# FP4 network: the gate product moves from GpSimd to VectorE, between the operations of the quantization

**Profile.** The page is one execution under the profiler, slowest core; times in us unless marked ns, Lnnn a source line. Parts: engine busy times, 40 slices in busy tenths (PEclk is TensorE's granted clock), DMA queues, the critical chain, the costliest instruction groups (busy, mean ns, idle before and its releaser), DMA issues. The chain is left out here.

```text
span 1548.4 us, 24488 instructions
## 1 busy us (share of the span) xinstructions
PE 1218.7 (79%) x6747; PEld 851.8 (55%) x6747; DVE 1161.7 (75%) x3195; ACT 831.8 (54%) x1477; POOL 166.5 (11%) x279
## 2 busy tenths in 40 slices
PE   3888888888775999999999887678898887614586
PEld 2455555555463777778777643445455554402465
DVE  6666666666468677777777768598989998696997
ACT  3555555555443988889888766643344442013232
POOL 0000000000013000000000055100000000001562
PEclk9999999999755999999999989879999998855887
DMA  5000000000000211111111000000000000000000
GB/s 189 2 1 0 0 0 0 0 0 0 1 1 3 63 48 41 47 46 43 44 45 44 25 1 1 1 1 0 0 0 0 0 0 0 0 15 0 7 20 27
DMA packets 21850, 27.61 MB, mean 18 GB/s; under 512 B 1665, under 2 KB 11378, under 8 KB 21810
## 3 DMA queue, kind: packets, MB, share of 16 engines
q1 hardware_dynamic: 21810, 27.13, 5.6%
HBM read 24.90 MB, written 2.23 MB: 18 GB/s over the span
## 5 line engine op out<-in xcount | busy, mean ns | idle before, releaser
L1078 DVE TENSOR_TENSOR ffn_hl<-ffnw_w1n,ffn_hh 128x512 fp32r<-128x512 f32 x256 | 172.0, 690 | 96.0 <-ACT ffn_hh L1060 90.6
L604 ACT ACTIVATE att_prob<-bank 128x384 f32<-128x384 f32 x256 | 111.6, 488 | 169.2 <-PE bank L430 169.2
L1054 ACT ACTIVATE ffnw_w1n<-bank,ffn_b1T 128x512 f32<-128x512 f32 x256 | 176.5, 689 | 27.7 <-PE bank L1020 17.0
L679 DVE TENSOR_REDUCE att_mx<-bank 128x3 f32<-128x384 f32 x256 | 130.2, 552 | 70.7 <-PE bank L416 70.7
L1060 ACT ACTIVATE ffn_hh<-ffnw_w1n 128x512 fp32r<-128x512 f32 x256 | 162.0, 633 | 8.1
L1455 PE MATMUL bank<-delta_mkq,const 128*128 128x256 f32 x256 | 121.1, 641 | 13.2 <-DVE delta_corr L1537 13.2
L1502 ACT ACTIVATE delta_kq<-bank 128x512 f32<-128x512 f32 x128 | 119.0, 1061 | 5.7 <-PE bank L1447 5.5
L1447 PE MATMUL bank<-xnT,delta_sel 128*128 (+1 forms) x256 | 74.1, 454 | 53.0 <-ACT delta_kq L1502 53.0
L1568 DVE TENSOR_TENSOR delta_mkq<-delta_state,delta_kq 128x512 f32<-128x512 f32 x128 | 82.5, 686 | 38.9 <-PE bank L1458 27.2
L1018 PE MATMUL bank<-ffn_xh,ffn_w1h 128*128 (+1 forms) x256 | 101.6, 397 | 2.3 <-DVE ffnw_w2n L1119 2.3
L1028 PE MATMUL bank<-ffn_hh,ffn_w2h 128*128 128x512 f32 x256 | 101.3, 396 | 0.7 <-DVE ffn_hl L1078 0.7
(11 more groups left out here) (249 smaller groups left out, 2831.6 us busy)
## 6 DMA issues: line engine op xcount, KB each, us to landing
ffnw_w2n<-gates SPq DMA_DIRECT2D x64, 256.0 KB, 3.1
x<-in_L_attn_x SPq DMA_DIRECT2D x4, 512.0 KB, 5.9
ffnw_w2n<-in_L_ffn_w SPq DMA_DIRECT2D x1, 2048.0 KB
out_x<-x SPq DMA_DIRECT2D x8, 256.0 KB, 2.2
const<-in_const SPq DMA_DIRECT2D x1, 912.0 KB
fp_wdn<-in_L_ffn_w_down SPq DMA_DIRECT2D x1, 176.0 KB, 3.0
gates<-ffn_gT SPq DMA_DIRECT2D x8, 16.0 KB
fp_wgn<-in_L_ffn_w_gate SPq DMA_DIRECT2D x2, 64.0 KB, 1.8
```

The source lines that it names most:

```text
L604: act.activation(prob[:, g % 2, r, :], bank[A_BANK + r][:, 0:3 * P], ACT.Exp).then_inc(p_ready, 1)
L679: dve.tensor_reduce(mx[:, :, g * R + r], bank[A_BANK + r][:, 0:3 * P].rearrange("p (k j) -> p k j", k=3), AX.X, ALU.max).then_inc(max_done, 1)
L1054: act.activation(hid[:, n % 4, :], bank[n % 4][:, :], ACT.Gelu_apprx_tanh, bias=b1T[:, n:n + 1]).then_inc(hid_ready, 1)
L1078: dve.tensor_tensor(hl[:, n % 4, :], hid[:, n % 4, :], hh[:, n % 4, :].bitcast(F32), ALU.subtract).then_inc(hl_ready, 1)
```

**Starting point.**

- median of 3 runs: 1555.39 us (1551.43 to 1555.79)
- the profiled execution: its own time, its span: 1550.2 us, 1548.4 us
- VectorE busy over the span: 1161.7 us (75%)
- TensorE busy over the span: 1218.7 us (79%)
- stretch from the first matmul of the FP4 loop to the end of the span: 1419.5 to 1548.4 us
- GpSimd's gate products (L1809): 53.0 us in 32 instructions
- GpSimd's copies of `xs` (L1803) inside the loop: 8.5 us in 6 instructions

**Computes.**

```python
def fp4_quant_dequant(x):                      # blocks of BLOCK = 16 along the last dim
    xb = x.reshape(shape[:-1] + (shape[-1] // BLOCK, BLOCK))
    scale = jnp.maximum(jnp.max(jnp.abs(xb), axis=-1, keepdims=True) / 6.0, 1e-12)
    q = _GRID[jnp.searchsorted(_MID, jnp.abs(xb / scale))] * jnp.sign(xb / scale) * scale
    return q.reshape(shape)

def fp4_linear(x, w):
    return jnp.einsum('bsk,nk->bsn', fp4_quant_dequant(x), fp4_quant_dequant(w))

gate = fp4_linear(x, w_gate)                   # 128 -> 352
y = fp4_linear(x, w_up)                        # 128 -> 352
h = silu(gate) * y
return fp4_linear(h, w_down)                   # 352 -> 128; added to x
```

**Patch.** VectorE takes the product `hid = up * silu`, reading the up projection from its PSUM bank; the tile `up` and ScalarE's copy into it are gone. The four products of block n + 1 stand between the operations of the quantization of block n, at four places. TensorE's projection into a pair of banks waits for the product that read them (`h_ready`), and the first product of a block waits until the transposes of the block two before have read that buffer of `hid`. GpSimd keeps the copies of `xs`.

```diff
-            def quantize(dve, v, data, n):
+            def quantize(dve, v, data, n, between=lambda k: None):
 ...
                 v.step(dve.tensor_reduce(top, blocks, AX.X, ALU.max, apply_absolute_value=True))
+                between(0)
                 v.step(dve.tensor_scalar(top, top, 1.0 / 6.0, 1e-12, ALU.mult, ALU.max))
                 v.step(dve.reciprocal(inv, top))
                 v.step(dve.scalar_tensor_tensor(out=q3, in0=blocks, scalar=1.0 - 2.0 ** -22, in1=wide(inv),
                                                 op0=ALU.mult, op1=ALU.mult))
+                between(1)
                 v.step(dve.tensor_scalar(qt[:, 0:n].bitcast(I32), qx[:, 0:n].bitcast(I32), 0x7F800000, None,
                                          ALU.bitwise_and))
                 v.step(dve.tensor_scalar(qp[:, 0:n], qt[:, 0:n], 1.0, None, ALU.max))
+                between(2)
 ...
                 v.step(dve.scalar_tensor_tensor(out=qx[:, 0:n], in0=qp[:, 0:n], scalar=-1.5 * 2.0 ** 22,
                                                 in1=qt[:, 0:n], op0=ALU.mult, op1=ALU.add))
+                between(3)
                 return dve.tensor_tensor(blocks, q3, wide(top), ALU.mult)
 ...
-                                pe.wait_ge(gu_ready, n * 4 + (k - 1))
+                                pe.wait_ge(h_ready, n * 4 + (k - 1))
 ...
-                            act.activation(silu[:, k, :], bank[2 * (k % 2)][:, 0:INTER], ACT.Silu)
-                            act.activation(up[:, k, :], bank[2 * (k % 2) + 1][:, 0:INTER],
-                                           ACT.Identity).then_inc(gu_ready, 1)
+                            act.activation(silu[:, k, :], bank[2 * (k % 2)][:, 0:INTER],
+                                           ACT.Silu).then_inc(gu_ready, 1)
 ...
-                    def gate(n, par):
-
-                        for k in range(4):
-                            pool.wait_ge(gu_ready, n * 4 + (k + 1))
-                            pool.tensor_tensor(hid[:, par, k, :], silu[:, k, :], up[:, k, :], ALU.mult).then_inc(h_ready, 1)
-
                     def phase(n, par):
-                        gate(n, par)
                         fetch(n + 1, 1 - par)
 ...
-                    def quantized(n, par):
+                    def gate(n, par, k):
+                        dve.wait_ge(gu_ready, n * 4 + (k + 1))
+                        if k == 0 and not known(n, 0, 1):
+                            dve.wait_ge(t_full, n * 3 - 3)
+                        dve.tensor_tensor(hid[:, par, k, :], bank[2 * (k % 2) + 1][:, 0:INTER], silu[:, k, :],
+                                          ALU.mult).then_inc(h_ready, 1)
+
+                    def quantized(n, par, more=True):
                         dve.wait_ge(h_ready, n * 4 + 4)
-                        quantize(dve, v, hid[:, par, :, :].rearrange("p k n -> p (k n)"), 4 * INTER).then_inc(q_ready, 1)
+                        quantize(dve, v, hid[:, par, :, :].rearrange("p k n -> p (k n)"), 4 * INTER,
+                                 (lambda k: gate(n + 1, 1 - par, k)) if more else (lambda k: None)).then_inc(q_ready, 1)
 ...
+                    for k in range(4):
+                        gate(0, 0, k)
                     quantized(0, 0)
 ...
-                    quantized(NI - 1, 1)
+                    quantized(NI - 1, 1, False)
```

More of the change, by code:

```diff
@@ L1702, in build @@
             silu = sbq("silu", [P, 4, INTER])
-            up = sbq("up", [P, 4, INTER])
             spare = sbq("spare", [P, 3])
@@ L1816, in _ @@
                     fetch(1, 1)
-                    gate(0, 0)
                     blocks(pool, phase)
-                    gate(NI - 1, 1)
                 @block.vector
```

**Predicted.** VectorE was taken to bound the FP4 loop: 13.7 us of work plus 3.0 to 3.5 us stall makes 16.7 to 17.2 us a period, some 3 us over 14.03, times six: 18 us on 1555.4, 1573 us, range 1563 to 1584.

**Effect.** Change in run time: +0.99%.

| | before | after |
|---|---|---|
| median | 1552.03 us (12 runs, 1547.91 to 1556.01) | 1566.81 us (12 runs, 1560.12 to 1573.19) |
| ratio, 95% interval | | 1.0099 [1.0083, 1.0116] |
| span of the profiled execution | 1548.4 us | 1563.3 us |
| VectorE busy over the span | 1161.7 us | 1161.5 us |
| from the end of block 0's quantization to the end of block 6's | 83.28 us, 13.88 a period | 98.60 us, 16.43 a period |

The change made the kernel 1% slower. VectorE's busy time is the same to 0.2 us: the products that came are as long as the stretching that went. All the difference between the two profiled executions lies in the six periods of the loop's middle: 15.3 us more there, 0.5 us less ahead of them, nothing behind them.

What follows compares the result with a forecast made beforehand.

Steps and rivals of the forecast that it cites:

- The direction: Whole kernel: slower by over 0.3%, chance 0.90; within 0.3% 0.06, faster by over 0.3% 0.04.
- the mechanism: FP4 loop: the first product waits for its block's first Silu, stalling VectorE some 3 us a block in six blocks.
- GpSimd's products stretched VectorE's operations by 2.4 us a block: Quantization on VectorE: some 0.6 us on each of four stretched operations taken away, 2.4 us a block.
- VectorE's own products would cost nearly as much, 2.1 us a block: VectorE in the FP4 loop: four added products out of PSUM, 0.52 us each, 2.1 us a block.
- the first product would start 5.0 to 5.9 us after the closing operation: Behind the maximum's reduction: Silu readiness delays the first product, while VectorE is done by 2.1 to 2.3 us.
- Stalls of 3.0 to 3.5 us: VectorE ahead of each first product: 3.0 to 3.5 us added to the period in six blocks.
- 14.03 us, one period: FP4 loop before: time between two closing operations, 1483.38 to 1497.41, with VectorE hardly idle.
- 13.7 were forecast: FP4 loop after: the period by VectorE's work alone, about 13.7 us, nearly as before.
- TensorE, with longer gaps, would rather run later than earlier: TensorE's transposes and projection: longer gaps make it later rather than earlier; no size given.
- Its way to no slowdown: TensorE transposes and projects so early that the first product never waits: six times -0.3 us, 1553 us; within 0.3% 0.06.

**Why the prediction was right.**

The kernel became 1.0% slower (1552.03 to 1566.81 us) because VectorE's first product of a block stands right behind the maximum's reduction, some 3 us before the Silu that it multiplies can exist: six stalls of 17.6 us in all in the profiled execution, one in each of the six periods between the closing operations (the last of the quantization) of the first and the seventh block. With the four products moved behind operations that end when their Silus are ready, and nothing else changed, the kernel took 1550.21 us, 0.9991 of before, with an interval of 0.9973 to 1.0009. That is shown, not argued.

- The forecast was 1573 us, 18 us slower than the 1555.39 us then known; measured were 15 us. The direction, the mechanism and the range held.
- It said that GpSimd's products stretched VectorE's operations by 2.4 us a block. Confirmed, a little smaller: the kernel before with its product left out had a period of 11.78 us against 13.88, 2.1 us less.
- It said that VectorE's own products would cost nearly as much, 2.1 us a block. Confirmed: with the stall gone the period was 13.8 us, 2.0 us over the 11.78. Each product took 0.525 us, but the operation behind it began 0.44 us after the product's start.
- It said that the first product would start 5.0 to 5.9 us after the closing operation, as the Silu's times of before read. Measured: 5.74, 5.14, 3.55, 5.24, 5.24 and 5.13 us. Stalls of 3.0 to 3.5 us were forecast; the average was 2.9. The one short stall, 1.42 us, is in the period in which TensorE transposed and projected at a granted clock of 1.00.
- It took 14.03 us, one period, for the kernel before; the six periods were 13.88 on the average and 16.43 after, 15.3 us in all. Beside the stall the period held 13.5 us where 13.7 were forecast. The forecast also started from the median of three runs, 1555.39 us, and the twelve runs gave 1552.03.
- It said that TensorE, with longer gaps, would rather run later than earlier. It did not: from the closing operation to the first Silu's start the six periods took 2.96 to 5.15 us after, 4.41 on the average, and 3.05 to 5.42 us before, 4.45 on the average. The stall comes from the product's place, not from a later TensorE.
- Its way to no slowdown, TensorE so early that the first product never waits, does not exist at this place: with 20 transposes added behind each contraction, so that TensorE's idle time was filled, the clock was 1.00 ahead of five of the six first products, and each still waited 1.43 us; that kernel took 1556.45 us, 1.0034 of before. The other half of the stall was the lower clock. It had been there before too, with a granted clock of 0.50 to 0.65 in five of the same six stretches, but VectorE did not need the Silu so soon.

TensorE stood idle for 3.7 us ahead of the transposes in each of the last five of the six periods of the kernel after, and four of them had a granted clock near 0.6 in the stretch that followed; with the gap filled to 1.5 us or less the stretch ran at 1.00, 2.4 GHz, in all five. In the kernel before, too, the one stretch at 1.00 followed the shortest idle time, 1.49 us. The Trainium skill, "TensorE: Matmul & The Clock Gate", section "What's actually happening", says that "the default state is throttled, and activity releases the throttle"; the run with the added transposes agrees, with 1.00 against 0.62. Why the one period ran at 1.00 behind the same idle time isn't shown.

**What to carry to other kernels.**

Before an operation is put into another engine's chain, read from the trace when its input can be ready after the event that starts the period (here the end of the quantization's closing operation), and give it the place in the chain that is reached then: VectorE reached the place 2.1 us after that event and the input came 3 us later, which cost 1%; the place that it reached at 5.7 us cost nothing. Moving work from a hidden engine to the one that bounds gains only what its contention cost, here 2.1 us a block, less what it costs there, 2.0 us. An engine's low clock or late order is free only as long as nobody waits for it.

**What the runs showed of the hardware.**

How much GpSimd stretches VectorE depends on what stands between VectorE's operations. In the kernel before, with GpSimd's products running side by side with a row of VectorE's operations on SBUF, each VectorE operation grew by 0.61 us (1.62 to 2.23, 0.89 to 1.50) and GpSimd's products grew from 0.93 us to 1.82 to 2.08 us on the average where four ran in a row. In the kernel with the four products moved, with GpSimd multiplying four tiles of the same size a block beside VectorE's products out of PSUM, VectorE lost 0.2 us a period. The rows show where: the product itself and a multiplication beside it took their usual 0.52 and 0.77 us, while an operation with no product in front of it, started 0.02 us behind a multiplication, took 1.50 us in place of 0.89.

```profile
1421.32 0.52 DVE L1835 TENSOR_TENSOR fp_hid<-bank,fp_silu 128x352 f32<-128x352 f32 x1 [3.73 <-ACT fp_silu L1780]
1421.36 0.77 POOL L1813 TENSOR_TENSOR fp_side<-fp_side 128x352 f32<-128x352 f32 x1 [2.46 <-ACT fp_silu L1780]
...
1472.67 0.77 POOL L1813 TENSOR_TENSOR fp_side<-fp_side 128x352 f32<-128x352 f32 x1 [4.31 <-ACT fp_silu L1780]
1472.69 1.50 DVE L1653 TENSOR_SCALAR fp_qt<-fp_qx 128x1408 int32<-128x1408 int32 x1
```

Two operations directly behind a product took 1.03 and 1.69 us in place of 0.89 and 1.61. A likely reading, argued only: GpSimd's hold of 0.6 us passes beside the 0.53 us of the product, and only the rest shows. A copy that GpSimd began together with the closing operation took 2.07 us and the operation its usual 1.61; alone the copy took 0.61. The two rows are from the timeline of the kernel with GpSimd's multiplications beside the moved products:

```profile
1452.02 1.61 DVE L1664 TENSOR_TENSOR fp_hid<-fp_qx,fp_qmax 128x1408 f32<-128x1408 f32 x1
1452.04 2.07 POOL L1807 COPY fp_xs<-xnT 128x512 f32 x1
```

GpSimd starts 0.02 us behind VectorE and ends 0.48 us after VectorE's 1.61 us are over: the numbers fit a transfer that waits until the other's whole operation is done. In the kernel before with the product left out, the copy started 0.02 us ahead, and there VectorE paid, 2.07 us in place of 1.62:

```profile
1457.69 0.61 POOL L1803 COPY fp_xs<-xnT 128x512 f32 x1 [8.12 <-PE bank L1734]
1457.71 2.07 DVE L1656 SCALAR_TENSOR_TENSOR fp_qt<-fp_qp,fp_qx 128x1408 f32<-128x1408 f32 x1
```

The Trainium skill, "SBUF — State Buffer", section "SBUF: two separate sides", calls the port pair that the two engines share an exclusive lock, which whoever starts first holds for the whole instruction; VectorE takes it where it runs in a two-port mode, or has two inputs in SBUF while GpSimd's instruction reads SBUF. The 2.23 us (1.62 + 0.61) and the copy's 2.07 us agree with it, VectorE's 2.07 us does so in who waits, and the products, which read one input from PSUM, did not stretch (0.524 us on the average beside GpSimd's multiplications, 0.525 without).
